# Pair 0's row maxima from 16-row fp32 scores, and a shared split of the first two pairs

**Trace summary.** One profiled execution on the slowest core, in us unless ns is written; L12 is line 12 of the kernel. 1 busy time (PEld: TensorE's weight loads), 2 busy tenths in 40 slices (PEclk: granted clock), 3 DMA queues, 4 the chain that ended last, 5 costly groups with the idle time before them and its releaser, 6 DMA issues.

```text
span 235.8 us, 4896 instructions
## 1 busy us (share of the span) xinstructions
PE 191.6 (81%) x1615; PEld 136.5 (58%) x1615; DVE 144.8 (61%) x483; ACT 112.6 (48%) x213; POOL 96.1 (41%) x130
## 2 busy tenths in 40 slices
PE   0649379588987998895988999998989997999960
PEld 0538235145743554543543454468989896999950
DVE  4798677973595649797687754748234442455420
ACT  2125152034767666675556747631555643666310
POOL 4300428800880486010000005005767777777440
PEclk9995958755899999999988999999999999999996
DMA  5912986565637464839744596020443433223000
GB/s 188 302 19 56 99 146 101 108 115 106 105 87 136 93 130 55 163 77 244 278 113 162 196 279 85 0 67 3 123 92 98 94 74 67 78 64 60 26 12 0
DMA packets 20332, 25.35 MB, mean 107 GB/s; under 512 B 3393, under 2 KB 16199, under 8 KB 20308
## 3 DMA queue, kind: packets, MB, share of 16 engines
q1 hardware_dynamic: 17817, 20.68, 38.8%
q0 software_dynamic: 1888, 3.81, 7.2%
q10 hardware_dynamic: 603, 0.54, 1.6%
HBM read 12.17 MB, written 3.62 MB: 67 GB/s over the span
## 4 chain that ended last, share of the span: by engine, by line
PE 42%; DMA 17%; DVE 15%; POOL 7%; issue 6%; SPq 5%; ACT 4%; ACTq 1%; POOLq 0%; DVEq 0%
PE bank L1558 9%; DMA stacks<-parts 7%; PE bank L1571 6%; DMA p_ring<-hb_scratch,id_u 5%; PE bank L1360 4%; PE bank L1313 4%; PE bank L1435 3%; DMA stacks<-stacks 3%; DVE smax L908 3%; PE bank L1342 3%; SPq L410 3%; PE bank L1291 3%; POOL r L507 2%; DMA hb_scratch<-h 2%; PE bank L1400 2%
## 5 line engine op out<-in xcount | busy, mean ns | idle before, releaser
L908 DVE TENSOR_REDUCE smax<-bank 128x2 f32<-128x384 f32 x96 | 51.2, 552 | 24.1 <-PE bank L1313 23.4
L668 ACT ACTIVATE p_ring<-bank 128x384 f32<-128x384 f32 x96 | 44.9, 495 | 33.0 <-PE bank L1342 31.6
L1313 PE MATMUL bank<-stacks 96*128 96x192 bf16 (+1 forms) x256 | 35.9, 276 | 10.3 <-DMA stacks<-stacks 4.0
L1342 PE MATMUL bank<-stacks 99*128 99x192 bf16 (+1 forms) x256 | 32.6, 257 | 3.1 <-ACT p_ring L668 2.8
L1313 PEld LDWEIGHTS bank<-stacks 96*128 96x128 bf16 (+1 forms) x256 | 15.6, 109 | 32.9 <-DVE smax L908 16.9
L1558 PE MATMUL bank<-p_ring,parts 128*128 128x128 f32 x208 | 27.2, 276 | 0.7 <-ACT f_ring L748 0.7
L1558 PEld LDWEIGHTS bank<-p_ring,parts 128*128 128x128 f32 x208 | 25.3, 192 | 0.9 <-DVE p_ring L1160 0.9
L742 ACT ACTIVATE p_ring<-bank 128x512 f32<-128x512 f32 x19 | 11.4, 598 | 26.8 <-PE bank L1558 26.8
L573 POOL DMA_INDIRECT out_dram<-oT,out_u x19 | 19.0, 1002 | 10.6 <-DVE oT L1186 6.3
L1342 PEld LDWEIGHTS bank<-stacks 99*128 99x128 bf16 (+1 forms) x256 | 17.7, 109 | 8.3 <-ACT p_ring L668 5.8
L556 POOL DMA_INDIRECT p_ring<-hb_scratch,id_u x19 | 19.3, 1014 | 6.5 <-issue 3.4
(11 more groups left out here) (171 smaller groups left out, 318.7 us busy)
## 6 DMA issues: line engine op xcount, KB each, us to landing
stacks<-in_w_dram SPq DMA_DIRECT2D x12, 512.0 KB, 4.8
stacks<-parts SPq DMA_DIRECT2D x47, 96.0 KB, 3.6
stacks<-stacks SPq DMA_DIRECT2D x14, 192.0 KB, 3.5
stacks<-stacks SPq DMA_DIRECT2D x16, 96.0 KB, 3.5
wp_sb<-in_wpack_dram SPq DMA_DIRECT2D x1, 900.0 KB, 6.5
hb_scratch<-h SPq DMA_DIRECT2D x3, 256.0 KB, 3.1
stacks<-in_wn_dram SPq DMA_DIRECT2D x1, 512.0 KB, 4.1
hx_scratch<-hn SPq DMA_DIRECT2D x1, 387.0 KB
```

The lines of the kernel that those rows point to most:

```text
L668: act.activation(p_ring[:, half % 2, TJ * (hd % 4) + ORDER[i], :, :], bank[2 + g % 2][:, 0:2 * SEQ].rearrange("p (s q) -> p s q", s=2), AC ...
L908: dve.tensor_reduce(smax[:, p % 2, j, 2 * hd:2 * hd + 2], bank[g % 2][:, 0:2 * SEQ].rearrange("p (s k) -> p s k", s=2), AX.X, ALU.max, neg ...
L1313: ins = pe.matmul(bank[g % 2][r0:r0 + rn, SEQ * s:SEQ * (s + 1)], q_st[p % NST][0:SROWS, 2 * hd + s, 128 * j + r0:128 * j + r0 + rn], k_st ...
L1342: ins = pe.matmul(bank[2 + g % 2][r0:r0 + rn, SEQ * s:SEQ * (s + 1)], k_st[p % NST][0:SROWS + NPART, 2 * hd + s, 128 * j + r0:128 * j + r0 ...
```

**Starting point.**

- time, median of 3 runs: 239.35 us (236.71 to 243.31)
- the profiled execution's own time: 237.85 us
- its span: 235.8 us
- busy PE / VectorE / ScalarE / GpSimd: 191.6 / 144.8 / 112.6 / 96.1 us
- 20.0 to 37.5 us: PE, VectorE, ScalarE, GpSimd busy: 12.01, 12.39, 6.99, 5.94 us; granted clock 0.71, DMA share 0.71
- 37.5 to 54.0 us: the same: 12.04, 14.04, 3.33, 8.31 us; 0.70, 0.70
- 54.0 to 76.5 us: the same: 20.16, 14.59, 14.47, 11.42 us; 0.84, 0.57
- 76.5 to 100.0 us: the same: 21.80, 16.19, 14.82, 11.42 us; 1.00, 0.60

**Task.**

```python
h = tok(x)                                   # (x_unfold @ W1n.T) mish * (x_unfold @ W2n.T), @ W3.T, + position
h = concatenate([h, txt], axis=1)            # 8 samples x 192 tokens x 128
def attn(x):                                 # x = layernorm(h)
    q, k = x @ Wq + bq, x @ Wk + bk          # 8 heads, two q and two k of depth 16 each
    v = x @ Wv + bv
    a1 = softmax(q1 @ k1.T * scale); a2 = softmax(q2 @ k2.T * scale)
    return (a1 - 0.5 * a2) @ v
h = h + attn(layernorm(h))
h = h + moe(layernorm(h)) + shared(layernorm(h))
```

**Patch.** Pair 0's scores for the maxima no longer come from stacks. `wide` projects four head slots at a time into 16-row bands at partitions 0, 32, 64 and 96, from the same weights, in fp32; ScalarE evacuates them to `qk_wide` with their own bias layout; `score0` multiplies bands 16 rows deep in TensorE's row groups, into one bank per slot. The stacks of pair 0 are still made, for its transposed scores, now from plain projections (`proj(0, n)`). The splits of pairs 0 and 1 (r = 0 to 7) are done by ScalarE (`hi`, `mid`) and GpSimd (`rest`, `low`); GpSimd alone still splits pairs 2 and 3. The last group's mish is spread over GpSimd and VectorE. Every half's gathers and copies are issued by SyncE with `gather_parts` and `copy_blocks`.

```diff
@@ SyncE
-            gather_pair0()
-            gather_second(0, 0)
-            gather_second(0, 1)
-            gather_second(1, 0)
-            copies_q0(True)
-            copies_q0(False)
-            gather_second(1, 1)
-            gather_second(2, 0)
-            gather_second(2, 1)
-            copy_blocks(0, 1)
+            for ch in range(2):
+                gather_parts(0, ch)
+                copy_blocks(0, ch)
             sp.wait_ge(h_mm, 3)
             ones_rows(2)
@@ GpSimd
+            def rest(r):
+                pool.wait_ge(hi_act, r + 1)
+                pool.tensor_tensor(f_ring[:, r % NF, :], f_ring[:, r % NF, :], parts[:, r % NF, 0, :], ALU.subtract).then_inc(rest_done, 1)
+
+            def low(r):
+                pool.wait_ge(rest_done, r + 1)
+                pool.wait_ge(mid_act, r + 1)
+                pool.tensor_tensor(parts[:, r % NF, 2, :], f_ring[:, r % NF, :], parts[:, r % NF, 1, :], ALU.subtract).then_inc(split_done[r % NF], 1)
...
+            for r in range(2):
+                rest(r)
+            low(0)
+            pool.wait_ge(ex_done, 3)
+            link(pool.tensor_scalar(gm[:, last], ex[:, last], 1.0, 2.0, ALU.mult, ALU.add))
+            link(pool.tensor_tensor(mu[:, last], gm[:, last], ex[:, last], ALU.mult))
+            link(pool.tensor_scalar(mu[:, last], mu[:, last], MISH_TOP, 0.0, ALU.min, ALU.add))
+            pool.tensor_scalar(mr[:, last], mu[:, last], 1.0, 2.0, ALU.mult, ALU.add).then_inc(mr_done, 1)
+            for r in range(2, 4):
+                rest(r)
+                low(r - 1)
+            low(3)
...
+            rest(4)
+            for r in range(5, ACT_SPLITS):
+                rest(r)
+                low(r - 1)
+            low(ACT_SPLITS - 1)
@@ ScalarE
-            act.wait_ge(bq_done, 1)
-            hi0(0)
-            hi0(1)
-            mid0(0)
-            mid0(1)
-            hi0(2)
-            hi0(3)
-            act.wait_ge(split_done[1], 1)
-            part0(act, 1, 2)
-            exp_gate(2)
-            copies_k0(True)
-            copies_k0(False)
-            copy_hnT(1)
+            act.wait_ge(bq_done, 2)
+
+            def f_hi(r):
+                evac_proj(r // 4, r % 4)
+                hi(r)
+
+            evac_wide(0, 0)
+            evac_wide(0, 1)
+            f_hi(0)
+            evac_wide(1, 0)
+            evac_wide(1, 1)
+            f_hi(1)
+            mid(0)
+            exp_gate(2)
+            f_hi(2)
+            mid(1)
+            f_hi(3)
+            mid(2)
+            evac_wide(2, 0)
+            mid(3)
+            evac_wide(2, 1)
+            copy_hnT(1)
+            f_hi(4)
+            f_hi(5)
+            mid(4)
+            evac_wide(3, 0)
+            mid(5)
+            evac_wide(3, 1)
+            evac_max(0, 0)
+            f_hi(6)
+            f_hi(7)
+            mid(6)
+            mid(7)
             normalise(LN_TEXT, 1)
-            for n in range(4):
-                evac_proj(1, n)
-            evac_max(0, 0)
@@ VectorE
+            def row_max0(g):
+                u, hd, i = pair0_tile(g)
+                dve.wait_ge(s_ready, g + 1)
+                a = 2 * (g % 2)
+                dve.tensor_reduce(smax[:, 0, ORDER[i], 2 * hd:2 * hd + 2], s_banks[:, a:a + 2, 0:SEQ], AX.X, ALU.max, negate=True).then_inc(s_max, 1)
@@ TensorE
+            def wide(u, m, tiles=range(TJ)):
...
+                w = (W("wk") if m else wq_s[:, :]).rearrange("p (c d g) -> p c d g", c=2, d=DH)
...
+                for a in range(4):
+                    slot = 4 * u + a
+                    ins = pe.matmul(dst[32 * a:32 * a + DH, t, :], w[:, slot // HSC, :, slot % HSC], src[:, t, :], start=True, stop=True)
+            def score0(g):
+
+                u, hd, i = pair0_tile(g)
+                j = ORDER[i]
+                if g < 2:
+                    pe.wait_ge(act_done, g + 1)
+                else:
+                    pe.wait_ge(s_max, g - 1)
+                pe.wait_ge(wide_done, 2 * u + 2)
+                for s in range(2):
+                    a = 32 * (2 * (g % 2) + s)
+                    for r0, rn, bb in batches(j):
+                        ins = pe.matmul(bank[2 * (g % 2) + s][r0:r0 + rn, 0:SEQ], qk_wide[a:a + DH, 0, u, 128 * j + r0:128 * j + r0 + rn],
+                                        qk_wide[a:a + DH, 1, u, SEQ * bb:SEQ * (bb + 1)], start=True, stop=True, tile_position=(a, r0))
+                ins.then_inc(s_ready, 1)
+            def stacked(p, ch):
+
+                pe.wait_ge(part_ld[p % NST][ch], 16 * 2 * NPART * (p // NST + 1))
+                pe.wait_ge(stack_ld[p % NST][ch], 16 * STACK_DMAS * (p // NST + 1))
@@ score_t
+                if p == 0 and g % GH == 0:
+                    stacked(0, hd // 4)
                 if g == 0:
-                    pe.wait_ge(act_done, 3)
+                    pe.wait_ge(s_max, TJ * HEADS)
@@ order on TensorE
+            image_tokens(1)
+            proj(0, 0)
+            for k in range(TJ * HEADS // 2):
+                score0(2 * k)
+                score0(2 * k + 1)
+                if k == 0:
+                    wide(1, 0)
+                    wide(1, 1)
+                elif k == 1:
+                    proj(0, 1)
+                    gates(2, 0)
+                elif k == 2:
+                    gates(2, 1)
+                    proj(0, 2)
+                elif k == 3:
+                    proj(0, 3)
+                    wide(2, 0)
...
+                elif k == 5:
+                    transposes(1)
+                    proj(1, 0)
...
+                elif k == 8:
                     max_rows(0, 0)
+                    proj(1, 2)
+                elif k < 11:
+                    proj(1, k - 6)
+            transposes(2)
             transposes(3)
```

More of the change, by code:

```diff
@@ L76, in sem @@
             return ctx.enter_context(nc.semaphore(name))
-        bank = [ctx.enter_context(nc.psum_tensor(f"bank{i}", [128, 512], F32)) for i in range(8)]
+        s_banks = ctx.enter_context(nc.psum_tensor("s_banks", [128, 4, 512], F32))
+        bank = [s_banks[:, i, :] for i in range(4)] + [ctx.enter_context(nc.psum_tensor(f"bank{i}", [128, 512], F32)) for i in range(4, 8)]
         NST = 3
@@ L121, in build_kernel @@
         bq4 = sb("bq4", [128, 2])
+        bqw4 = sb("bqw4", [128, 2, 2])
+        bw = sb("bw", [128, 2, 4])
         peb = sb("peb", [128, 128])
@@ L157, in build_kernel @@
         p_ring = sb("p_ring", [128, 2, GH, 2, SEQ])
+        qk_wide = p_ring[:, 0, :, :, :].rearrange("p g s q -> p (g s q)")[:, 0:2 * (HS // 4) * PT].rearrange("p (m u t) -> p m u t", m=2, u=HS // 4)
         oT = sb("oT", [128, 2, 2, PT])
@@ L218, in build_kernel @@
         cast_done = sem("cast_done")
+        bw_zero, ld_bw = sem("bw_zero"), sem("ld_bw")
         wq_done = sem("wq_done")
-        hi0_done, r1_done, mid0_done, mid1_done = [sem(n) for n in ("hi0_done", "r1_done", "mid0_done", "mid1_done")]
+        wide_done, rest_done, hi_act, mid_act = [sem(n) for n in ("wide_done", "rest_done", "hi_act", "mid_act")]
         w_ld, w_cp = sem("w_ld"), sem("w_cp")
@@ L226, in build_kernel @@
         tok_mm = sem("tok_mm")
-        inner_done = sem("inner_done")
+        inner_done, mr_done, rec_done = sem("inner_done"), sem("mr_done"), sem("rec_done")
         ex_done = sem("ex_done")
@@ L235, in build_kernel @@
         bq_done = sem("bq_done")
-        misc_ready, misc0_ready = sem("misc_ready"), sem("misc0_ready")
+        misc_ready = sem("misc_ready")
         out_read = sem("out_read")
@@ L243, in build_kernel @@
         max_ld = [[sem(f"max_ld{i}{c}") for c in range(2)] for i in range(NST)]
-        quarter_ld = sem("quarter_ld")
         init_done = sem("init_done")
@@ L278, in proj_items @@
             return [("proj", p, n) for n in range(5)]
-        PROJ0_BANKS = (6, 7, 0, 1)
-        misc_order = [("proj", 0, 4)] + proj_items(1) + [("max", 0, 0)]
+        WIDE = [("wide", u, m) for u in range(HS // 4) for m in range(2)]
+        ROWS0 = [("proj", 0, n) for n in range(5)]
+        misc_order = WIDE[0:2] + ROWS0[0:1] + WIDE[2:4] + ROWS0[1:4] + WIDE[4:6] + ROWS0[4:5] + proj_items(1)[0:2] + WIDE[6:8] + [("max", 0, 0)] + proj_items(1)[2:5]
         for p in range(PAIRS):
@@ L313, in evacuated @@
             kind, p, n = item
+            if kind == "wide":
+                return wide_done, 2 * p + n + 1
             if kind == "proj":
-                return (f_done, 4 * (p - 1) + n + 1) if n < 4 else (v_done, p + 1)
+                return (f_done, 4 * p + n + 1) if n < 4 else (v_done, p + 1)
             if kind == "hnT":
@@ L330, in tok_bank, with hi_of, mid_of, pair0_tile @@
         def tok_bank(i, m):
[L332 to L344, removed]
+            if i == 2:
+                return bank[5][:, 256 * m:256 * (m + 1)]
+            return bank[2 * i + m][:, 0:128]
+        ACT_SPLITS = 8
+        def hi_of(r):
+            return (hi_act, r + 1) if r < ACT_SPLITS else (hi_done, r - ACT_SPLITS + 1)
+        def mid_of(r):
```

(186 more changed lines are left out.)

**Forecast.** The prediction took PE, at least 82% busy from the loop to 170 us, to carry any shift of the loop's start to the end; half-stacks start it 6 us later than 53.78, so 239.35 + 6 = 245 us, range 237 to 253.

**Outcome.** Slower: a run takes 5.2% more time than it did.

The changed kernel takes 250.31 us (median of 10 runs, 246.32 to 253.20) against 238.02 us for the kernel before, timed beside it: a ratio of 1.0516, 95% interval 1.0440 to 1.0592. The profiled execution took 246.13 us, at the low end of what this kernel takes, with a span of 244.3 us; so the spans differ by only 8.5 us of the 12.3.

A forecast was written before the change was run, and what follows sets the result against it.

The forecast's parts named there:

- the maxima are not what the loop waits for: Start of the loop over pairs: pair 0's maxima end near 45 us, while three half-stacks come later, by 60 us.
- The gain itself: Ahead of the loop: pair 0's maxima can start without stacks, some 10 us earlier.
- the fp32 work is cheap: TensorE ahead of the loop: extra projections cost little, as fp32 matmuls in column groups overlap (32 of 498 ns in 3.4 us).
- SyncE's row of half-stacks sets the start: Ahead of the loop: SyncE gathers all halves one after another, ready at 36, 46 and 60 us; loop starts 6 us later.
- The spacing of the forecast: SyncE's half-stacks: first half 30 + 4 + 2.4 = 36, second + 3.6 + 4 + 2.4 = 46, pair 1's + 10 + 4 = 60 us.
- the end of the first splits: Ahead of SyncE's first gathers: split of pair 0's first keys ends near 30 us, behind wide projections and between mish steps.
- The forecast gain on the other side: Start of the loop: splits end near 26 us, landings overlap better, kernel takes 233 us; faster by over 2% had chance 0.16.
- the shift reaches the end: From the loop on: PE is at least 82% busy to 170 us, so a shift of the loop's start shifts the end.

**Why the prediction was right on the sign and short on the size.**

The kernel became 5.2% slower (250.31 us against 238.02); forecast were 245 us and a loop over pairs that starts 6 us later. The main cause is that the loop over pairs, which fills TensorE for the rest of the attention, starts 10.7 us later (64.47 us against 53.78), because pair 1's first half-stack (the gathered bf16 parts of queries and keys of 8 head slots) is not yet in place; TensorE stands still from 54.3 to 64.4 us. With the splits of the first halves moved ahead and SyncE's order changed, and everything else of the change left in, the loop starts at 55.44 us and the ratio to the kernel before falls from 1.0516 to 1.0074 (0.9977 to 1.0170, from two of ten runs); by medians, 243.88 against 240.29 us, 3.6 of the 12.3 us remain.

- **That the maxima are not what the loop waits for** was right. It was forecast that they would end near 45 us and that half-stacks would come later. They ended at 50.7 us (the last reduction starts at 50.19 and takes 0.54), the transposes issued behind them at 54.25, and the stacks were there at 64.4. The gain itself was over-rated: the first of the 24 reductions starts 10.6 us earlier than before (23.05 against 33.66), as forecast, but the last ends only 2.2 us earlier (50.73 against 52.89). Why they spread over 27.7 us instead of 19.2 was not tested.
- **That the fp32 work is cheap** was right as far as it was tested. Matmuls 16 rows deep ran nearly four at once. Leaving out six of eight extra projections gave a ratio of 1.0416 instead of 1.0516, by the middle values about 2.4 us, within overlapping intervals; and the run that brought most of the time back has all of them in. Their place in the order is another matter: see the first splits below.
- **That SyncE's row of half-stacks sets the start** was right in kind. The forecast walked from the split of pair 0's first keys (30 us) through its first half copied (36), its second (46) and pair 1's first half landed (60); measured were 34.0, 39.2, 49.3 and 64.5. The spacing of the forecast was good; its first number was off, and the loop came 4.5 us later than forecast.
- **The mis-sized term is the end of the first splits**, forecast near 30 us, measured at 33.96. GpSimd's timeline in the changed kernel shows what stands in front (start, us, line, tiles):

```profile
27.53 0.91 POOL L480 TENSOR_TENSOR f_ring<-f_ring,parts 128x384 f32<-128x384 f32 x1 [3.30 <-ACT parts L645]
...
29.32 0.41 POOL L518 TENSOR_SCALAR stacks<-stacks 128x256 f32<-128x256 f32 x1
...
31.79 0.41 POOL L521 TENSOR_SCALAR stacks<-stacks 128x256 f32<-128x256 f32 x1
32.16 0.92 POOL L480 TENSOR_TENSOR f_ring<-f_ring,parts 128x384 f32<-128x384 f32 x1
33.04 0.92 POOL L485 TENSOR_TENSOR parts<-f_ring,parts 128x384 bf16<-128x384 f32 x1
```

  The first keys' last part (33.04 to 33.96) comes behind four mish steps (29.32 to 32.20) and behind another split's subtraction (32.16). GpSimd is not all of it. The keys' first subtraction waits 3.30 us, until 27.53, for ScalarE's high part, and the last one needs the middle part, which ScalarE makes only at 30.53:

```profile
26.93 0.52 ACT L645 ACTIVATE parts<-f_ring 128x384 bf16<-128x384 f32 x1
...
30.53 0.51 ACT L649 ACTIVATE parts<-f_ring 128x384 bf16<-128x384 f32 x1
```

  So without mish steps, and with ScalarE's order as it is, the last part could have begun at 31.04 us, 2 us earlier, no more. The keys' projection stands behind extra projections on TensorE and behind their evacuations on ScalarE. With all of this moved behind the first splits, on all three engines, the last gather was issued by 28.5 us instead of 34.5.
- **Whether splits or SyncE's order weigh more** was asked of the changed kernel and of three edits of it. The loop starts at 64.5 us with neither changed, 60.75 with the splits ahead, 57.0 with SyncE's order changed and 55.4 with both; the ratios are 1.0516, 1.0224, 1.0295 and 1.0074. The two share one queue: with early splits alone, SyncE stops at the second half's parts; with the new order alone, it stops at splits that are late, and the loop then waits inside, 1.80 us for rows of ones that were moved back and 1.62 us for a stack. Which is the larger in time isn't told apart, as the intervals of the middle two overlap.
- **The forecast gain on the other side**, a loop that starts at about 48 us with the maxima, was out of reach in this order of the engines: maxima end at 50.7 us and the transposes of pairs 2 and 3, which wait 4.01 us for ScalarE's normalisation behind its splits, at 54.25. That is half a microsecond behind the start of the loop before, so with stacks in time and nothing else moved the change had next to nothing to win.
- **That the shift reaches the end** was right for the changed kernel's profile: 179.8 us from the loop's start to the end of the span, against 182.0 before. The way back was not as clean: with both edits 186.6 us lie behind the start (242.0 - 55.44), in one execution. The measured loss by medians, 12.3 us, is above the 10.7 us of the shift; what makes up the difference stays open, and the profiled execution is among the fastest of its kernel.

The copies within a stack must wait for the gathers to land, as they read what those write: the Trainium skill, page "DMA: Bandwidth & Descriptors", section "Two DMAs through the same engine are not ordered", asks for a wait on the first DMA's semaphore before a dependent one is issued. What the wait costs is in the trace of the changed kernel: 2.15 us from the last issue (34.53) to the first copy (36.68) in the first half, 3.27 us in the second (43.59 to 46.86). The same page of the Trainium skill, section Rules for kernel authors, says that spreading DMAs over issuing engines adds no bandwidth and only saves issue time. No run here tests it: the change moved five of pair 0's DMAs from ScalarE to SyncE, but together with all the rest.

**What to carry to other kernels.**

Before starting a stage earlier, list everything that its successor waits for, and find which arrives last: here the maxima were made free of the stacks, and the loop behind them still needed three half-stacks. When one queue issues DMAs in order and waits for landings between them, an item that is needed late but stands early holds all behind it; order the queue by when each half is needed, and order the engines that feed it the same way. Work that can wait (a mish step, a projection whose user is not the bottleneck) belongs behind the operation that such a queue is waiting for. Then look at what the new order has pushed back: here rows of ones and a later half became waits inside the loop.

**What the runs showed of the hardware that was not expected.**

- Ahead of the loop, with 4.1 us more TensorE work in about the same stretch, the granted clock was 0.87 against 0.69 in the kernel before, and 0.92 to 0.96 in the three edits that keep all the extra projections. It was 0.50 (1.2 GHz, the lower level) in the 10.1 us in which TensorE stood still. The loop's first pass still ran at 0.92, against 0.84 before. More work alone does not settle the level: in the trace of the kernel with two extra projections it was 0.50 from 40.0 to 59.3 us, with TensorE busy for 18.82 of 19.30 us. What set it there stays open.
- From the last gather of a half to its first copy 2.15 us passed where the half's gathers were spread over 11.27 us, and 4.8 us (23.36 to 28.17) in the kernel before, where its six were issued within 3.2 us and others behind them. Crowding may be the reason; no run varies it alone.
